# Residual tokens moved to DRAM while the expert matrices stream: two more pages of room

## The edit

- Each unit of x1 is stored to a DRAM tensor `x1_kept` once it is computed. When all 4 stores are done and the second layernorm has read x1, matrices 17 and 18 are loaded into the room of `xt`. The pages are now 23, the refilled pages still 9, so that matrices from 23 on go into pages 0 to 8.
- Behind the last matrix, x1 is fetched back into `xt` in two transfers of 1 MiB. VectorE waits for them ahead of its first addition to the result.
- The packed weights of the tokens' attention come behind matrix 28 instead of 26.
- The early score pairs keep their order; pairs 6 and 7 stand between the up and down projections of expert 15 instead of behind the down projection of expert 14.
- Dummy matmuls: `busy(5)` in expert 15 and `busy(7)` ahead of the transposed probabilities go; `busy(6)` in expert 9 and `busy(5)` in experts 10 and 11 come.
- The late scores' second half is split round the first transposition. All sums of early exponentials but the first two move on VectorE behind the keys and values of the late slots. The expert bias is waited for on `slot_loaded`, and a few semaphores are merged.

```diff
-PAGES, REFILLED = 21, 9
+PAGES, REFILLED = 23, 9
-COMB_BEHIND = 26
+COMB_BEHIND = 28
-BETWEEN = {13: (2,), 14: (5,)}
-AFTER = {12: (0, 1), 13: (3, 4), 14: (6, 7)}
+BETWEEN = {13: (2,), 14: (5,), 15: (6, 7)}
+AFTER = {12: (0, 1), 13: (3, 4)}
...
-    place = [at["page0"] + k * page for k in range(17)] + [at["w"], at["n2"], at["n2"] + page, at["slot_w"]]
+    place = [at["page0"] + k * page for k in range(17)] + [at["xt"], at["xt"] + page, at["w"], at["n2"],
+                                                               at["n2"] + page, at["slot_w"]]
...  dispatch_phase, SyncE
-            sp.wait_ge(sem.x1_ready, U - 1)
-            sp.wait_ge(sem.x1_last, 1)
+            for u in range(U):
+                if u < U - 1:
+                    sp.wait_ge(sem.x1_ready, u + 1)
+                else:
+                    sp.wait_ge(sem.x1_last, 1)
+                sp.dma_start(x1_kept[u // 2].rearrange("p (j d) -> p j d", d=D)[:, half(u)], X[:, u // 2, half(u)]) \
+                    .then_inc(sem.x1_moved, 16)
             sp.dma_start(t.rows[:, :, :], slot_rows).then_inc(sem.slot_loaded, 16)
+            sp.wait_ge(sem.x1_moved, 16 * U)
+            sp.wait_ge(sem.n2_ready, U)
+            load_matrix(sp, sem, pages, 17, experts)
+            load_matrix(sp, sem, pages, 18, experts)
             sp.wait_ge(sem.s_done, U)
-            sp.dma_start(t.bias[:, :], expert_bias).then_inc(sem.bias_loaded, 16)
+            sp.dma_start(t.bias[:, :], expert_bias).then_inc(sem.slot_loaded, 16)
             sp.wait_ge(sem.ptr_done, 2 * B)
-            load_matrix(sp, sem, pages, 17, experts)
+            load_matrix(sp, sem, pages, 19, experts)
             sp.wait_ge(sem.u_done, B)
-            load_matrix(sp, sem, pages, 18, experts)
-            load_matrix(sp, sem, pages, 19, experts)
+            load_matrix(sp, sem, pages, 20, experts)
+            load_matrix(sp, sem, pages, 21, experts)
...  slot_phase, SyncE
+            released(17)
+            released(18)
+            for b in range(B):
+                sp.dma_start(x1[:, b], x1_kept[b].rearrange("p (j d) -> p j d", d=D)).then_inc(sem.x1_moved, 16)
...  slot_phase, VectorE
-            for i in range(4):
-                sum_early(i)
             add_y(1, NA, E)
-            for i in (4, 5):
+            for i in (0, 1):
                 sum_early(i)
...
-            for i in (6, 7):
+            for i in range(2, T * B // 2):
                 sum_early(i)
...
+            dve.wait_ge(sem.x1_moved, 16 * (U + B))
             for i in range(len(outs)):
                 add_out(i)
...  slot_phase, TensorE
+                if e == PRELOADED - 1:
+                    busy(6)
+                if e in (PRELOADED, PRELOADED + 1):
+                    busy(5)
                 if e >= PRELOADED:
-                    if e == E - 1:
-                        busy(5)
...
-            scores_late(0)
-            scores_late(1)
+            scores_late(0, 0)
+            scores_late(0, 1)
+            scores_late(1, 0)
             scores_transposed(0)
+            scores_late(1, 1)
             scores_transposed(1)
...
-            busy(7)
```

More of the change, by code:

```diff
@@ L62 @@
 th_done t2_dve s_min mn_made sum_made p_scaled u_done p_kept1 qT_done qT_kept qb_built mk_kept sel_built ht_zeroed
[L63 to L69, removed]
+comb_loaded stored bqp_zeroed o_var o_pow k_kept kbA_made y_done kbB_zeroed kbB_made v_kept vb_made g_made pA_pool
+oc_pow ug_done ug_biased ug_silu yt_done y_kept mA_done mA_act sA_sub eA_made mB_done sT_done cB_kept sT_kept sB_sub
+eB_made pt_done oc_done pt_kept ao_zeroed sq_made ao_done ao_kept pick_made o_done o_step o_ln ot_done ht_kept ot_kept
+bqp_made crow_zeroed hgt_made o2_made mA_dve sA_done mxA_made smA_made k_done v_done cA_done cA_hi cA_kept mB_kept
+cB_done sB_done mx_made sm_made pA_dve nv_done nv_kept page0 page1 page2 page3 page4 page5 page6 page7 page8 page9
+page10 page11 page12 page13 page14 page15 page16 page17 page18 page19 page20 page21 page22 x1_moved u_up stats_step
+oc_squared oc_mean x1_added wo_step ones_made pB_dve pB_pool
 """
@@ L99, in mixer_moe @@
         keep, pages = sbuf_plan(nc)
-        dispatch_phase(nc, sem, ps, keep, pages, x, mix_w, slot_w, slot_rows, expert_bias, experts)
-        slot_phase(nc, sem, ps, keep, pages, expert_bias, comb_w, experts, out)
+        x1_kept = nc.dram_tensor("x1_kept", [B, P, T * D], F32, kind="Internal").ap()
+        dispatch_phase(nc, sem, ps, keep, pages, x, mix_w, slot_w, slot_rows, expert_bias, experts, x1_kept)
+        slot_phase(nc, sem, ps, keep, pages, comb_w, experts, x1_kept, out)
 def sbuf_plan(nc):
@@ L183, in sbuf_plan @@
     run(place[15], place[15] + 2 * page, ("squares", [P, BUFS, OT, D], F32), ("pT", [P, BUFS, OT * HQ], F32))
-    run(place[18], place[18] + 2 * page, ("sB", [P, 2, HT * B * H * (nb + 1)], F32), ("rc", [P, 2, HT * B * H], F32),
+    run(place[20], place[20] + 2 * page, ("sB", [P, 2, HT * B * H * (nb + 1)], F32), ("rc", [P, 2, HT * B * H], F32),
         ("g", [P, 2, HT * B * H], F32), ("sT", [P, 2, HS], F32), ("nv", [P, B, C, D], F32))
@@ L205, in arrived @@
             sem.page10, sem.page11, sem.page12, sem.page13, sem.page14, sem.page15, sem.page16, sem.page17, sem.page18,
-            sem.page19, sem.page20)[page_of(m)]
+            sem.page19, sem.page20, sem.page21, sem.page22)[page_of(m)]
 def load_matrix(sp, sem, pages, m, experts):
@@ L212, in load_matrix, with dispatch_phase @@
     sp.dma_start(pages[page_of(m)][:, :], experts[e][:, n * PAGE:(n + 1) * PAGE]).then_inc(arrived(sem, m), 16)
-def dispatch_phase(nc, sem, ps, keep, pages, x, mix_w, slot_w, slot_rows, expert_bias, experts):
+def dispatch_phase(nc, sem, ps, keep, pages, x, mix_w, slot_w, slot_rows, expert_bias, experts, x1_kept):
     t = keep
@@ L755, in _, with slot_phase @@
             weighted_sums(1, 1)
-def slot_phase(nc, sem, ps, t, pages, expert_bias, comb_w, experts, out):
+def slot_phase(nc, sem, ps, t, pages, comb_w, experts, x1_kept, out):
     UG, YE, RES, SPARE = 0, 2, 7, 3
@@ L991, in _ @@
             v.memset(ps[:, GA, 0:NG * TOK], 0.0).then_inc(sem.ao_zeroed, 1)
-            dve.wait_ge(sem.slot_loaded, 32)
+            dve.wait_ge(sem.slot_loaded, 48)
             v.tensor_tensor(t.sq_bo[:, :], slot_query, d_bo, ALU.add).then_inc(sem.sq_made, 1)
@@ L1002, in _ @@
             dve.wait_ge(sem.sq_made, 1)
-            v.tensor_tensor(t.o[:, :], ps[0:TOK, GA + 1, 0:D], t.sq_bo[:, :], ALU.add).then_inc(sem.o_kept, 1)
-            dve.wait_ge(sem.o_kept, 1)
+            v.tensor_tensor(t.o[:, :], ps[0:TOK, GA + 1, 0:D], t.sq_bo[:, :], ALU.add).then_inc(sem.o_step, 1)
+            dve.wait_ge(sem.o_step, 1)
             v.bn_stats(t.o_st[:, :], t.o[:, :]).then_inc(sem.o_step, 1)
-            dve.wait_ge(sem.o_step, 1)
+            dve.wait_ge(sem.o_step, 2)
             v.bn_aggr(t.o_mv[:, :], t.o_st[:, :]).then_inc(sem.o_step, 1)
-            dve.wait_ge(sem.o_step, 2)
+            dve.wait_ge(sem.o_step, 3)
             v.tensor_scalar(t.o_v[:, 0:1], t.o_mv[:, 1:2], EPS, None, ALU.add)
@@ L1014, in _ @@
             v.scalar_tensor_tensor(t.oln[:, :], t.o[:, :], t.o_v[:, 1:2], ln_g, ALU.add, ALU.mult).then_inc(sem.o_step, 1)
-            dve.wait_ge(sem.o_step, 3)
+            dve.wait_ge(sem.o_step, 4)
             dve.wait_ge(sem.o_pow, 1)
@@ L1031, in add_bias @@
                 dve.wait_ge(sem.ug_done, e + 1)
-                if e == 0:
-                    dve.wait_ge(sem.bias_loaded, 16)
                 v.tensor_tensor(t.sg[:, q], ps[:, UG + q, :], t.bias[:, 0:2 * D], ALU.add).then_inc(sem.ug_biased, 1)
@@ L1040, in gate @@
                 v.scalar_tensor_tensor(t.hg[:, q], t.sg[:, q, 0:D], own[:, e:e + 1], t.sg[:, q, D:2 * D],
-                                       ALU.mult, ALU.mult).then_inc(sem.hg_made, 1)
-                dve.wait_ge(sem.hg_made, e + 1)
+                                       ALU.mult, ALU.mult).then_inc(sem.hgt_made, 1)
+                dve.wait_ge(sem.hgt_made, 2 * e + 1)
                 if e >= 2:
@@ L1118, in centred_output_weights @@
                 v.tensor_scalar(t.bo_h[:, :], comb["bo"], t.wo_mv[:, C, 0:1], 1.0 / H, ALU.subtract, ALU.mult) \
-                    .then_inc(sem.wo_centred, 1)
+                    .then_inc(sem.wo_step, 1)
             for e in range(E):
@@ L1230, in _ @@
             mm, tr = nc.tensor.matmul, nc.tensor.transpose
-            pe.wait_ge(sem.slot_loaded, 32)
+            pe.wait_ge(sem.slot_loaded, 48)
             pe.wait_ge(sem.ao_zeroed, 1)
@@ L1247, in _ @@
             for n, src in enumerate((t.oln, t.o)):
-                pe.wait_ge((sem.o_ln, sem.o_kept)[n], 1)
+                pe.wait_ge((sem.o_ln, sem.o_step)[n], 1)
                 for c in range(C):
@@ L1272, in down @@
                 q, m = e % 2, 3 * e + 2
-                pe.wait_ge(sem.hgt_made, e + 1)
+                pe.wait_ge(sem.hgt_made, 2 * e + 2)
                 if e == NA:
@@ L1341, in late_rows, with scores_late @@
```

(14 more changed lines are left out.)

## What the kernel has to compute

```python
# layer 1: gated linear recurrence over the sequence, as a residual
n  = layernorm(x)
z  = sigmoid(n @ Wz + bz);  ht = n @ Wh + bh
h  = scan(h[s] = (1 - z[s]) * h[s-1] + z[s] * ht[s])
x1 = x + layernorm(h)                       # the residual tokens

# layer 2: 16 slots, 16 experts, as a residual
n2 = layernorm(x1)
o  = q + mha(q, n2, n2, d_W...)             # q: the 16 slot queries, 16 heads
for e in range(16):                         # expert e works on slot e alone
    t = layernorm(o[:, e]) * g[e] + b[e]
    y[:, e] = (silu(t @ W1[e] + b1[e]) * silu(t @ Wg[e] + bg[e])) @ W2[e] + b2[e]
o  = o + y
out = x1 + layernorm(mha(n2, o, o, c_W...)) # every token attends to the 16 slots
```

## Baseline

| what | value |
|---|---|
| time, median of 3 runs | 274.44 us (272.75 to 282.05) |
| time of the profiled execution | 272.73 us |
| its span, slowest core | 271.2 us (cores 268.0 to 271.2) |
| busy: TensorE, VectorE, ScalarE, GpSimd | 206.6, 135.6, 73.5, 49.7 us |
| DMA from HBM, to HBM | 55.89 MB, 2.10 MB |
| DMA share and rate, 150 to 200 us | 1.00, 341 to 342 GB/s |
| granted TensorE clock, 150 to 175 us | 0.59 |
| last matrix transfer issued | 195.4 us |

### Profiler output for the unedited kernel

The page is one execution under the profiler, slowest core; times in us unless marked ns, Lnnn a source line. Parts: engine busy times, 40 slices in busy tenths (PEclk is TensorE's granted clock), DMA queues, the critical chain, the costliest instruction groups (busy, mean ns, idle before and its releaser), DMA issues.

```text
span 271.2 us, 4375 instructions; the slowest of 8 cores (268.0 to 271.2 us)
## 1 busy us (share of the span) xinstructions
PE 206.6 (76%) x1470; PEld 132.5 (49%) x1470; DVE 135.6 (50%) x343; ACT 73.5 (27%) x155; POOL 49.7 (18%) x85
## 2 busy tenths in 40 slices
PE   0399999659686789548997256649898899999991
PEld 0355565344233678225664022327576657358880
DVE  0685757898643712234545142121555455189443
ACT  0223363624636510201121000010100053223561
POOL 2187051637110000100000000002000002014552
PEclk9999999977799999879999565655999998688998
DMA  6999999999200131849999999999999400000135
GB/s 173 327 317 342 313 343 338 348 342 332 66 0 2 40 99 56 253 95 288 303 347 326 340 338 343 338 346 340 342 338 342 158 0 4 0 1 2 39 116 155
DMA packets 9285, 58.26 MB, mean 215 GB/s; under 512 B 1040, under 2 KB 1040, under 8 KB 2864
## 3 DMA queue, kind: packets, MB, share of 16 engines
q1 hardware_dynamic: 9264, 57.99, 65.0%
HBM read 55.89 MB, written 2.10 MB: 214 GB/s over the span
## 4 chain that ended last, share of the span: by engine, by line
PE 33%; DMA 9%; DVE 7%; issue 4%; ACT 3%; DVEq 1%; SPq 0%; POOLq 0%; POOL 0%; ACTq 0%
DMA expert_page<-experts 9%; PE ps L1265 8%; PE ps L1472 5%; PE ps L1280 4%; PE ps L1365 3%; PE ps L1347 2%; DVE sg L1034 2%; PE ps L1397 2%; ACT sg L901 2%; PE ps L1297 2%; DVE hg L1040 2%; DVE hgT L1045 1%; PE ps L1457 1%; PE ps L1245 1%; PE ps L1440 1%
## 5 line engine op out<-in xcount | busy, mean ns | idle before, releaser
L1265 PE MATMUL ps<-expert_page,hT 128*32 128x256 f32 x512 | 38.1, 441 | 11.9 <-DMA expert_page<-experts 11.3
L901 ACT ACTIVATE sg<-sg 128x512 f32<-128x512 f32 x16 | 10.1, 630 | 94.8 <-DVE sg L1034 94.8
L1265 PEld LDWEIGHTS ps<-expert_page,hT 128*32 128x32 f32 x512 | 20.0, 124 | 26.3 <-issue 21.1
L661 PE MATMUL ps<-nT,w 128*128 128x512 f32 x64 | 31.4, 642 | 0.2 <-DVE nT L483 0.2
L1280 PE MATMUL ps<-expert_page,hgT 128*32 128x256 f32 x256 | 21.1, 445 | 11.6 <-DVE hgT L1045 10.8
L1034 DVE TENSOR_TENSOR sg<-ps,bias 128x512 f32<-128x512 f32 x16 | 11.0, 689 | 29.8 <-PE ps L1265 29.8
L684 PE MATMUL ps<-n2T,mk 128*128 128x512 f32 x32 | 18.0, 716 | 8.1 <-DVE n2T L526 5.5
L661 PEld LDWEIGHTS ps<-nT,w 128*128 128x128 f32 x64 | 12.8, 208 | 14.3 <-issue 14.3
L1280 PEld LDWEIGHTS ps<-expert_page,hgT 128*32 128x32 f32 x256 | 9.5, 123 | 20.7 <-issue 19.1
L645 PE MATMUL ps<-ident,n 128*128 128x128 f32 x64 | 10.1, 311 | 12.3 <-DVE n L474 11.3
L645 PEld LDWEIGHTS ps<-ident,n 128*128 128x128 f32 x64 | 8.8, 161 | 15.9 <-issue 15.9
(11 more groups left out here) (169 smaller groups left out, 313.0 us busy)
## 6 DMA issues: line engine op xcount, KB each, us to landing
expert_page<-experts SPq DMA_DIRECT2D x48, 1024.0 KB, 21.9
xt<-x SPq DMA_DIRECT2D x4, 512.0 KB, 10.3
out<-xt SPq DMA_DIRECT2D x8, 256.0 KB, 2.7
comb_w<-comb_w SPq DMA_DIRECT2D x1, 1155.0 KB, 18.3
w<-mix_w SPq DMA_DIRECT2D x1, 1044.0 KB, 8.2
slot_w<-slot_w SPq DMA_DIRECT2D x1, 786.0 KB, 31.9
bias<-expert_bias SPq DMA_DIRECT2D x1, 264.0 KB, 2.5
rows<-slot_rows SPq DMA_DIRECT2D x1, 128.0 KB, 2.3
```

The lines of the kernel that those rows point to most:

```text
L661: last = mm(ps[:, PROJ[u][e] + k, :], w[:, c, e * P:(e + 1) * P], t.nT[:, u % 2, c], start=(c == 0), stop=(c == C - 1))
L901: a.activation(t.sg[:, q], t.sg[:, q], ACT.Silu).then_inc(sem.ug_silu, 1)
L1265: last = mm(ps[ROWS * j:ROWS * (j + 1), UG + q, n * D:(n + 1) * D], t.hT[:, c, e * ROWS:(e + 1) * ROWS], w[:, c, j * D:(j + 1) * D], start ...
```

## Forecast, written ahead of the run

The prediction took the stream of matrices to bound the kernel where the change acts. It summed 6.2 + 2.7 + 1.5 + 2 = 12.4 us, expected about 11, and predicted 263 us, 80% range 258 to 269 us.

## On the chip

The kernel now needs 5.3% less time.

The kernel is faster: the ratio of its time to the time before is 0.9471, 95% interval 0.9387 to 0.9555; by the 274.44 us of before that is 259.9 us, and the two executions that it rests on took 259.64 and 259.75 us.

The account below looks back on a forecast made before the run.

Parts of the forecast that it names:

- two matrices less in the full stretch of the DMA: Two 1 MiB matrices move into the 84 to 96 us gap; work behind the last DMA wait starts 6.2 us earlier.
- The store and the fetch of x1: Store falls into the DMA gap, fetch (about 6 us) runs behind the last matrix; both counted as nothing.
- The score pairs in the place of the dummies of expert 15: Two pairs ahead of expert 15's up projection replace dummies that filled the wait for the gate: 2.5 to 3 us less.
- The new dummies and the clock: Dummies in experts 10 and 11 may bring the high clock back sooner; 1.5 us counted, as matrices 36 and 37 land first.
- the removal of the seven dummies ahead of the transposed probabilities: Dummies ran to 247.7 us, scaled tiles ready at 244.4 us: about 2 us gained, the rest lost to VectorE and GpSimd.
- The way to the other side: Without the last dummies the clock falls; TensorE's last 18 us or so at half rate, about 280 us.

## Looking back

### Why the prediction was right in its main step and off in a size

**The main cause: two matrices less in the full stretch of the DMA.** The prediction said that two matrices of 1 MiB, loaded into the room of x1 while the DMA idles, take 6.2 us out of the stream ahead of every matrix from 23 on, and that all engine work behind the last wait for a matrix follows. Shown: with the two pages alone put into the kernel before, it took 0.9753 of the time before (0.9715 to 0.9791) and its cores 6.7 us less in the median, and the last wait for a matrix ended 49.6 us behind the first up projection of the experts. With everything but the pages it ended 56.0 us behind it, and 55.4 us in the kernel before. With one page instead of two it came to 51.3 and 53.1 us on two cores, and the cores took 3.8 us more than with both pages. So about half of the 13.9 us that the whole change gave in the median of the cores is this one step.

**The store and the fetch of x1 cost nothing**, as predicted. The first up projection starts at 120.1 us against 119.9 us, and the fetch lands by 214 us, 27 us ahead of the first addition to the result, which waits for GpSimd. This is read from the trace; no run had the store and the fetch without a page gained.

**The score pairs in the place of the dummies of expert 15**: 2.5 to 3 us were counted. The stage from expert 12's up projection to expert 15's down projection went from 34.8 to 31.6 us, 3.2 us. With the pairs at their old place and the pages in place it took 35.1 us; with the pairs moved and the new dummies left out, 31.9 us. The step was right.

**The new dummies and the clock**: 1.5 us were counted. With them left out, the granted clock from 150 to 175 us was 0.64 to 0.79 on six cores (0.80 to 0.93 with them), the way from expert 11's down to expert 12's up projection was 7.9 us as before instead of 5.4 us, and the cores took 2.3 us longer. With the dummies kept and the pages left out, that way took 5.7 to 6.5 us, so the clock is the work of the dummies and not of shorter waits for matrices. The mechanism was right and the size too small. The prediction held back because the next matrices had to land first; in the traces expert 12's up projection waits for no matrix, before or after. The Trainium skill (TensorE: Matmul & The Clock Gate, What's actually happening) says that the throttled level is the default and that activity lifts it; in this stretch the case agrees, with the same down projection at 1.93 us behind a wait and 1.07 us behind dummies. Against that rule, the clock also fell while TensorE was busy, as the next paragraph tells.

**The step that failed in its size is the removal of the seven dummies ahead of the transposed probabilities.** The prediction gave it one price, "about 2 us, the rest lost to VectorE and GpSimd, which become the limit there". Runs showed two prices in its place, by whether TensorE's clock falls during the matmuls just ahead, which make nv, the values times the output weights. Where it falls, the dummies run mostly at the low level, 5.70 us instead of 3.18 us, in TensorE's own path. With them put back into the changed kernel the cores took 4.3 us longer, 262.65 against 258.35 us (measured on two chips), and the time was 0.9638 of before instead of 0.9471; 3.7 us of this lie in the stages from nv to the last transposed probabilities, 23.3 against 19.6 us. Where the clock held, these stages took 20.2 us with the dummies and 18.8 us without, 1.4 us: there VectorE does become the limit, as predicted, with waits of 0.61 and 0.85 us. Where it fell, the limit is the clock: the first 12 transpositions take 2.77 us instead of 1.47 us, and on core 7 of the changed kernel TensorE does not wait for VectorE there at all.

In the kernel before, the clock fell there on two of the eight cores. The dummies took 3.18 or 3.19 us on six cores, but 4.86 and 4.45 us on cores 5 and 7, which were the slowest of the eight (270.8 and 271.2 us) and so set the time. The prediction read its price from core 7 and did not see that this core's clock had begun to fall. That its 2 us lie between the two prices is luck.

**The way to the other side**, a clock that falls for the last 18 us without the dummies and makes 280 us, did not come. The clock did fall, with the dummies as well as without them, but it came back: the later matmuls on the outputs take 1.89 us for eight as before, and the stage from the last transposed probabilities to the end is 11.2 us (11.4 before). Dummies that stand behind the fall can't prevent it; they bring the clock back ahead of the transpositions, and cost more than that saves.

**The sum**: 12.4 us were added up and 11 us expected, 263 us. It came to 13.9 us in the median of the cores and, by the ratio, to 14.5 us of time, 259.9 us, near the lower end of the range of 258 to 269 us. Taking 1.4 us off the sum was not borne out: the stream gave 0.5 us more than counted (6.7 for 6.2), the pairs 0.5 us (3.2 for 2.7), the new dummies about 0.8 us. The terms don't add without overlap: 6.7 + 2.3 + 3.2 + 4.3 is 16.5 us, more than the whole. By the stages of the first profiled executions, 269.4 against 256.4 us in the median of the cores, the seven dummies gave only 0.3 us (1.6 us less to the first transposed probabilities, 1.3 us more to the last), as the clock had fallen ahead of them on two cores only. On the chips of the experiments the cores before took some 3 us more than in that execution, and the kernel before was not profiled there. A clock that fell on more of its cores would fit, but is not shown; how much of the 4.3 us belongs to the difference from before stays open. The split late scores and the moved sums, at nothing in the prediction, were not tested apart; the stages to the late scores and to nv changed by -0.6 and +0.3 us.

### What to carry to other kernels

Where a stream of weights is the limit in one stretch and idle in another, look for room that is held only for a later use. Here the two extra transfers that took such a tensor away and back cost nothing that the trace shows, as both lay outside the stretch in which the engines wait for the stream, and the gain was the bytes moved over the measured rate (6.7 us for an estimate of 6.2 us). Read what is behind the last DMA wait in the chain too, since each term there comes on top. Matmuls that only keep the clock up belong into a wait that has to be waited anyway: there 16 of them gained 2.3 us. On TensorE's own path seven of them cost 1.4 us where the clock held and 3.7 us in the median, where it had fallen ahead of them on most cores. A price read from one core's row may hold for that core alone; look whether the same row has the same length on the others.

### What the runs showed of the hardware that was not expected

TensorE's granted clock fell from its high to its low level, 2.4 to 1.2 GHz, while the engine was busy without a pause: within the back-to-back matmuls that make nv, half of them with a single row of weights, the same two instructions went from 0.69 to 1.22 us. With the seven dummies behind them it was back for the transpositions (1.47 us for 12); without dummies it came back within the transpositions and the first outputs. On which of the eight rows it fell differed: on core 2 it was between 228 and 229 us in the changed kernel with the seven dummies put back, and between 230 and 231 us in the changed kernel itself. On some cores it did not fall there at all: core 2 of the kernel before took 0.70 us for the last of them. What makes it fall is not shown.
